# Experts' layers on four banks and two alternating pairs of banks; the last attention group on other banks

**Profiler page.** The page is one execution under the profiler, slowest core; times in us unless marked ns, Lnnn a source line. Parts: engine busy times, 40 slices in busy tenths (PEclk is TensorE's granted clock), DMA queues, the critical chain, the costliest instruction groups (busy, mean ns, idle before and its releaser), DMA issues.

```text
span 350.1 us, 10940 instructions
## 1 busy us (share of the span) xinstructions
PE 333.8 (95%) x4767; PEld 218.9 (63%) x4767; DVE 184.4 (53%) x300; ACT 164.8 (47%) x294; POOL 57.2 (16%) x129
## 2 busy tenths in 40 slices
PE   8899999989999999999997999996999999999993
PEld 4478998977777777777765767653544435444531
DVE  0322338645355656544556445552756667667673
ACT  1222464444445555454465435533565657445631
POOL 0000020404222232223302121100201101110100
PEclk9699999999999999999999999998999999999998
DMA  8999880010000000000000400000000700000001
GB/s 216 405 391 368 351 341 25 3 33 2 4 2 3 2 4 2 3 2 5 2 2 2 112 16 3 2 2 0 2 0 3 144 19 21 30 32 2 30 32 60
DMA packets 10626, 23.41 MB, mean 67 GB/s; under 512 B 4892, under 2 KB 7236, under 8 KB 9556
## 3 DMA queue, kind: packets, MB, share of 16 engines
q1 hardware_dynamic: 8098, 21.56, 17.7%
q10 hardware_dynamic: 2482, 1.16, 1.4%
HBM read 20.58 MB, written 2.13 MB: 65 GB/s over the span
## 4 chain that ended last, share of the span: by engine, by line
PE 89%; DVE 5%; DMA 3%; issue 1%; ACT 1%; SPq 0%; ACTq 0%; DVEq 0%
PE bank L709 87%; DMA x_sb<-in_x 3%; PE bank L1036 2%; DVE rstd L522 1%; DVE s_t L486 1%; DVE h2w L650 1%; DVE o_sb L514 1%; DVE x_t L524 0%; ACT w_t L356 0%; PE bank L886 0%; ACT std L369 0%; SPq L184 0%; DVE y_sb L658 0%; DVE var L664 0%; DVE o_ln L673 0%
## 5 line engine op out<-in xcount | busy, mean ns | idle before, releaser
L356 ACT ACTIVATE w_t<-bank 128x512 f32<-128x512 f32 x64 | 34.7, 595 | 59.5 <-PE bank L709 59.4
L709 PE MATMUL bank<-x_sb,a_w 64*64 64x256 f32 (+1 forms) x1024 | 58.8, 380 | 0.9 <-DMA x_sb<-in_x 0.9
L650 DVE SCALAR_TENSOR_TENSOR h2w<-bank,nb,w_bc 128x512 f32<-128x512 f32 x64 | 45.1, 746 | 25.5 <-PE bank L709 25.1
L709 PEld LDWEIGHTS bank<-x_sb,a_w 64*64 64x64 f32 x1024 | 48.3, 136 | 10.2 <-issue 2.4
L514 DVE TENSOR_TENSOR o_sb<-bank,dup 128x512 f32<-128x512 f32 x64 | 41.1, 684 | 24.4 <-PE bank L709 24.3
L709 PE MATMUL bank<-h,w_s 64*64 64x512 f32 x256 | 43.9, 594 | 0.4 <-DVE h2w L650 0.4
L709 PE MATMUL bank<-x_t,w_s 64*64 64x512 f32 x256 | 41.9, 603 | 0.0
L425 ACT ACTIVATE h<-bank,scb 128x512 f32<-128x512 f32 x32 | 24.9, 778 | 32.7 <-PE bank L709 32.7
L486 DVE COPY s_t<-bank 64x256 f32<-64x256 f32 x32 | 19.6, 612 | 37.9 <-PE bank L709 37.6
L332 ACT ACTIVATE s_t<-bank 64x256 f32<-64x256 f32 x32 | 19.9, 623 | 41.1 <-PE bank L709 40.8
L344 ACT ACTIVATE q_sb<-bank 128x512 f32<-128x512 f32 x64 | 34.9, 607 | 4.0 <-PE bank L709 4.0
(11 more groups left out here) (102 smaller groups left out, 339.6 us busy)
## 6 DMA issues: line engine op xcount, KB each, us to landing
x_sb<-in_x SPq DMA_DIRECT2D x8, 1152.0 KB, 9.2
x_sb<-in_x SPq DMA_DIRECT2D x8, 896.0 KB, 11.8
w_bc<-w_dram SPq DMA_DIRECT2D x4, 512.0 KB, 7.0
result<-o_ln SPq DMA_DIRECT2D x8, 256.0 KB, 2.1
g_bc<-in_L_ffn_g ACTq DMA_DIRECT2D x1, 256.0 KB, 15.2
s_bc<-in_L_ffn_v ACTq DMA_DIRECT2D x1, 256.0 KB, 15.5
wg<-in_L_tok_W ACTq DMA_DIRECT2D x2, 72.0 KB
wg<-in_L_tok_W SPq DMA_DIRECT2D x2, 72.0 KB
```

The source lines that it names most:

```text
L356: nc.scalar.activation(dst, bank[w_bank[j]][:, :].rearrange("p (k h t) -> p k h t", k=2, h=HP), ACT.Copy).then_inc(w_done, 1)
L650: nc.vector.scalar_tensor_tensor(h2w[:, n % 2, j, ep, :], bank[z2_ring[i % 3]][:, :], nb2[:, ep:ep + 1], w_bc[:, ep, cols], ALU.max, ALU.m ...
L709: return nc.tensor.matmul(o, lhs_t, rhs, start=start, stop=stop, skip_group_check=True)
```

**Old kernel.**

| | before |
|---|---|
| median of 3 runs | 351.6 us (349.92 to 353.42) |
| the profiled execution's own time | 351.93 us |
| its span | 350.1 us |
| TensorE busy | 333.8 us (95%) |
| VectorE / ScalarE / GpSimd busy | 184.4 / 164.8 / 57.2 us |

**Computes.**

```python
# x: (8, 64, 128, 64); patches of 16 with stride 8, edge padded; h: (8, 1024, 64)
h = rfft(patches) as [real, imag] @ W.T
qs = einsum('bti,hij->bhtj', h, Q);  es = einsum('hij,buj->bhui', E, h)
r  = einsum('bhtu,bhui->bti', tril(einsum('bhtj,buj->bhtu', qs, h)), es)
x1 = layernorm(h + r)
w  = softmax(mean(x1, axis=0) @ Wr + br)                 # gates, one row per token
a  = relu(bn1(einsum('bfd,edh->bfeh', x1, W1) + b1))     # layer 1
a  = relu(bn2(einsum('bfeh,ehk->bfek', a, W2) + b2))     # layer 2
y  = einsum('bfeh,ehd->bfed', a, Wo) + bo                # layer 3
out = layernorm(x1 + einsum('bfed,fe->bfd', y, w))
```

**Modification.** It lays out the banks anew. In the experts layer 1 turns through four banks; layer 2 takes one of two pairs of banks per step, and layer 3, the output rows, the logits and the gate rows of the second half take the pair whose turn it is. The last attention group's outputs go to the bank `f_bank`, and VectorE copies them out (`last_rows`) and takes one of its `w_t` copies (`last_values`). Token unit 7 goes to banks 6 and 7, and the token rows of group 2 stand ahead of unit 6 on TensorE. Four warming matmuls stand ahead of the first token unit instead of two.

```diff
     q_bank, p_bank, w_bank, r_bank, f_bank = (0, 1), (2, 3), (4, 5), 6, 7
-    z1_ring, z2_ring, y_bank, t_bank = (0, 1, 2), (3, 4, 5), 6, 7
+    z1_ring = (0, 1, 2, 3)
+    pairs_of_banks = ((4, 5), (6, 7))
...
     g_own, g_done = sem("g_own"), sem("g_done")
+    x1_raw = sem("x1_raw")
     lg_mm, lg_done, lg_max, lg_sub, ex_done, ex_sum, ex_rec, gate_done = [
...
+    def out_bank(m):
+        return f_bank if m == NG - 1 else r_bank
...
     def unit_bank(u):
-        return (2, 4)[u % 2]
+        return 6 if u == NU - 1 else (2, 4)[u % 2]
+    def turns(s):
+        return s + max(0, (s - 2) // EP) + (s > 8) + (s > 12)
+    def z2_bank(s, j):
+        return pairs_of_banks[turns(s) % 2][j]
+    def y_banks(n):
+        return pairs_of_banks[(turns(EP * n + 1) + 1) % 2]
+    def gate_bank(s):
+        return pairs_of_banks[(turns(s) + 1) % 2][0]
+    t_last, y_last = pairs_of_banks[(turns(NS - 1) + 1) % 2]
+    t_end = pairs_of_banks[turns(NS - 1) % 2][0]
+    def t_bank(n):
+        return t_end if n == NF - 1 else t_last if n == NF - 2 else y_banks(n + 2)[0]
+    def y_bank(n):
+        return y_last if n == NF - 1 else y_banks(n + 1)[1]
...
         def values(m, xx):
             hh = 2 * m + xx
-            for j in range(2):
+            for j in range(1 if hh == 2 * NG - 1 else 2):
                 act.wait_ge(w_mm, 2 * hh + j + 1)
...
         def hidden1(s):
                 rows = scb[:, :, 0, :] if j == 0 else swp[:, :, :]
-                nc.scalar.activation(h1[:, s % 2, j, :], bank[z1_ring[(2 * s + j) % 3]][:, :], ACT.Relu,
+                nc.scalar.activation(h1[:, s % 2, j, :], bank[z1_ring[(2 * s + j) % 4]][:, :], ACT.Relu,
                                      bias=rows[:, 1, ep:ep + 1], scale=rows[:, 0, ep:ep + 1]).then_inc(h1_done, 1)
...
                 root(NG - 1)
-            if s == 5:
+            if s == 6:
                 exponent(1)
             if s == 12:
-                bias_rows(1, y_bank)
+                bias_rows(1, gate_bank(12))
             if n >= 2 and ep == 1:
...
                 out_root(n - 2)
-            if s == NS - 2:
-                out_square(NF - 2)
-            if s == NS - 1:
-                out_root(NF - 2)
+        out_square(NF - 2)
+        out_root(NF - 2)
         out_square(NF - 1)
...
         def normalize(m):
             dve.wait_ge(rstd_done, m + 1)
-            nc.vector.tensor_tensor(x1_t[:, p, tok(c)], bank[r_bank][:, 0:GT], rstd[:, :],
-                                    ALU.mult).then_inc(x1_done, 1)
+            src = bank[r_bank][:, 0:GT] if m < NG - 1 else x1_t[:, p, tok(c)]
+            nc.vector.tensor_tensor(x1_t[:, p, tok(c)], src, rstd[:, :], ALU.mult).then_inc(x1_done, 1)
...
+        def last_values():
+            m = NG - 1
+            dve.wait_ge(w_mm, 4 * NG)
+            dve.wait_ge(r_mm, m - 1)
+            dst = w_t[:, m % 2, 1, :, 128:256].rearrange("p h (k t) -> p k h t", k=2)
+            nc.vector.tensor_copy(dst, bank[w_bank[1]][:, :].rearrange("p (k h t) -> p k h t", k=2,
+                                                                       h=HP)).then_inc(w_done, 1)
+        def last_rows():
+            m = NG - 1
+            dve.wait_ge(r_mm, NG)
+            dve.wait_ge(sq_done, NG)
+            nc.vector.tensor_copy(x1_t[:, m % PAIRS, tok(m // PAIRS)], bank[f_bank][:, 0:GT]).then_inc(x1_raw, 1)
         for m in range(NG):
...
                 output_biases()
+            if m == NG - 1:
+                last_values()
             if m >= 1:
...
         def hidden2(s):
                     dve.wait_ge(y_mm, n - 1)
-                nc.vector.scalar_tensor_tensor(h2w[:, n % 2, j, ep, :], bank[z2_ring[i % 3]][:, :], nb2[:, ep:ep + 1],
+                nc.vector.scalar_tensor_tensor(h2w[:, n % 2, j, ep, :], bank[z2_bank(s, j)][:, :], nb2[:, ep:ep + 1],
                                                w_bc[:, ep, cols], ALU.max, ALU.mult).then_inc(h2w_done, 1)
...
             if s == 0:
+                last_rows()
                 dve.wait_ge(w_loaded, 32)
...
             hidden2(s)
-            if s == 0:
+            if s == 2:
+                dve.wait_ge(x1_raw, 1)
                 normalize(NG - 1)
-            if s == 4:
-                logits(1, y_bank)
-            if s == 6:
+            if s == 5:
+                logits(1, y_banks(1)[0])
+            if s == 7:
                 gates(1)
             if s == 8:
-                gate_rows(1, y_bank)
+                gate_rows(1, gate_bank(8))
             if n >= 2 and ep == 1:
...
                 residual(n - 1)
-            if s == NS - 2:
-                out_variance(NF - 2)
-            if s == NS - 1:
-                out_scale(NF - 2)
+        out_variance(NF - 2)
+        out_scale(NF - 2)
         residual(NF - 1)
...
         def tokens(u):
             pe.wait_ge(x_loaded[p % 2][half], 32 * (p // 2 + 1))
-            if u >= 2:
+            if u == NU - 1:
+                pe.wait_ge(st_done, 3)
+                pe.wait_ge(par_done, 1)
+                pe.wait_ge(state_done, 2)
+            elif u >= 2:
                 pe.wait_ge(t_act, u - 1)
...
         def inter(m, xx):
             else:
-                pe.wait_ge(t_act, NU)
-                pe.wait_ge(t_dve, NU)
+                pe.wait_ge(t_act, NU - 2)
+                pe.wait_ge(t_dve, NU - 2)
             pe.wait_ge(g_done, 2 * m + 2)
...
         def outputs(m):
             pe.wait_ge(w_done, 4 * m + 4)
-            if m:
+            if m == NG - 1:
+                pe.wait_ge(state_done, NG)
+                pe.wait_ge(st_done, NG)
+            elif m:
                 pe.wait_ge(x1_done, m)
...
                 for j in range(2):
-                    mm(bank[r_bank][ROWS[j], 0:GT], e_c[:, j, hp, :], w_t[:, m % 2, j, hp, :], start=(hp == 0),
+                    mm(bank[out_bank(m)][ROWS[j], 0:GT], e_c[:, j, hp, :], w_t[:, m % 2, j, hp, :], start=(hp == 0),
                        stop=False)
...
         def variance(m):
             pe.wait_ge(sq_done, m + 1)
+            if m == NG - 1:
+                pe.wait_ge(x1_done, m)
             for j in range(2):
...
         def state(m):
             pe.wait_ge(st_done, m + 1)
+            if m == 2:
+                pe.wait_ge(t_act, NU)
+                pe.wait_ge(t_dve, NU)
             for k in range(KC):
...
-        keep_clock(2)
+        keep_clock(4)
         pe.wait_ge(a_act, 2)
...
         state(1)
-        tokens(6)
         token_rows(2)
+        tokens(6)
         tokens(7)
...
         def layer1(s):
                 i = 2 * s + j
-                if i >= 3:
+                if i >= 4:
-                    pe.wait_ge(h1_done, i - 2)
+                    pe.wait_ge(h1_done, i - 3)
                 for e2 in range(2):
-                    last = mm(bank[z1_ring[i % 3]][ROWS[e2 ^ j], :], w1_s[ROWS[j], 2 * ep + e2, :],
+                    last = mm(bank[z1_ring[i % 4]][ROWS[e2 ^ j], :], w1_s[ROWS[j], 2 * ep + e2, :],
                               x1_t[ROWS[j], p, FT * c2:FT * c2 + FT])
...
         def layer2(s):
-            ep = s % EP
+            n, ep = s // EP, s % EP
             if s == 0:
                 pe.wait_ge(w2_ready, 1)
-                pe.wait_ge(state_done, NG)
                 pe.wait_ge(w_done, 4 * NG)
+            if s == 1:
+                pe.wait_ge(x1_done, NG - 1)
+                pe.wait_ge(x1_raw, 1)
+                pe.wait_ge(std_done, NG)
             for j in range(2):
                 pe.wait_ge(h1_done, i + 1)
-                if i >= 3:
-                    pe.wait_ge(h2w_done, i - 2)
+                if n and ep == 3 and j == 0:
+                    if n == 1:
+                        pe.wait_ge(lg_done, 2)
+                    else:
+                        pe.wait_ge(o_ready, n - 1)
+                elif n and ep == 3:
+                    pe.wait_ge(y_done, n)
+                elif (n and ep == 2) or s in (9, 13):
+                    pe.wait_ge(h2w_done, i - 1)
+                elif s >= 2:
+                    pe.wait_ge(h2w_done, i - 3)
                 for e2 in range(2):
-                    last = mm(bank[z2_ring[i % 3]][ROWS[e2], :], w2_s[ROWS[e2 ^ j], 2 * ep + e2, :],
+                    last = mm(bank[z2_bank(s, j)][ROWS[e2], :], w2_s[ROWS[e2 ^ j], 2 * ep + e2, :],
                               h1[ROWS[e2 ^ j], s % 2, j, :])
...
         def layer3(n):
-            if n == 0:
-                pe.wait_ge(lg_done, 2)
-            else:
-                pe.wait_ge(y_done, n)
-            if n == 1:
-                pe.wait_ge(gt_done, 2)
-            if n == 2:
-                pe.wait_ge(wbo_done, 2)
+            pe.wait_ge(h2w_done, 2 * (EP * n + EP) + 2 if n < NF - 1 else 2 * NS - 2)
             for ep in range(EP):
...
         def out_rows(n):
             pe.wait_ge(y_done, n + 1)
-            if n:
+            if n == 0:
+                pe.wait_ge(gt_done, 2)
+            elif n == 1:
+                pe.wait_ge(wbo_done, 2)
+            elif n < NF - 2:
```

(36 more changed lines are left out.)

**Estimate beforehand.** TensorE, busy 95% of the span, was taken to set the time, through its waits and granted clock. Sum: 351.6 + 4.1 + 2.9 + 3.4 + 1.2 - 2.6 - 1.7 - 2.7 = 356.2 us, range 352.3 to 359.8.

**Outcome.** Slower: a run takes 1.9% more time than it did.

The changed kernel takes 358.1 us (median of four runs, 356.9 to 358.8) against 351.0 us for the kernel before (median of four runs too): a ratio of 1.0189 between the means, with a 95% interval of 1.0128 to 1.0251. Its profiled execution took 358.4 us, with a span of 356.6 us.

A forecast was written before the change was run, and what follows sets the result against it.

The forecast's parts named there:

- 4.1 us idle for the copy of state 1: Token rows of group 2, ahead of unit 6: TensorE idles 4.1 us, from 60.7 until VectorE's state copy ends at 64.8.
- 2.9 us more for unit 7: Before token unit 7: TensorE waits 2.9 us more for VectorE's token-row copy, made after its 2.46 us of unit-6 copies.
- two drops of the clock, 3.4 us: TensorE's early waits: two drops to a lower clock, each losing 1.7 us, 3.4 us in all.
- the 1.7 us of clock comes back: Last attention group: with its 2.6 us wait gone, the 1.7 us lost to lowered clock is regained.
- 1.2 us for the warming matmuls: Kernel start: two more warming matmuls push the first tokens back, an estimated 1.2 us net.
- 2.6 us of wait removed for the last group: Last attention group: outputs no longer wait for the normalisation of the group before, a gain of 2.6 us.
- 0.45 us per round: Experts: new banks return about 0.45 of about 0.6 us lost per round, 2.7 us over six rounds.
- the rings of three: Experts: rings of three delay layers 1 and 2, losing about 0.6 us per round.
- The microsecond that the prediction kept for a new wait: Logits: their new wait may take a microsecond of the experts' gain again.

**Why the prediction was right: the early order costs more than the banks give.**

The forecast was 356.2 us, between 352.3 and 359.8, and the kernel took 358.1. The main cause is the order of the token units. With that order put back, and unit 7's banks and waits with it, the changed kernel took 346.9 us, 0.987 of the kernel before; the same part alone, on the kernel before, took 362.7 us, 1.033 of it.

The step "4.1 us idle for the copy of state 1" held: 4.12 us in the trace. In the kernel before, unit 6 stood between TensorE's work on state 1 and the token rows and hid VectorE's copies and batch-norm steps. The step "2.9 us more for unit 7" held too: 3.07 us, and with VectorE's copy of the token rows moved ahead of unit 6's copies it went to nothing and the kernel took 353.3 us. Unit 7 needs that copy because its new banks, 6 and 7, hold the token rows; whether the order costs this second wait with unit 7 on its old banks was not run.

The step "two drops of the clock, 3.4 us" was right in kind and wrong as a sum of two certain things. The changed kernel's profile shows one drop, worth 1.7 us, behind the 4.12 us of idle time: the token rows and unit 6 took 9.3 us there, and 7.6 with the first wait filled by warming matmuls. The 3.07 us left the clock up. With the new order alone, on the kernel before, both waits lowered it, for 2.7 and 2.9 us, and with the first wait filled the second one did, for 1.7. Over all profiles the waits of 4.1 us lowered the clock three times of three, those of 3.1 us twice of three, the 2.6 us for the last normalisation once of two, and the 2.2 us for the gates twice of eight. In these few profiles a drop is a chance, and the longest wait never escaped it. What decides a single case stayed open.

For the same reason the step "the 1.7 us of clock comes back" took a chance for a certainty: the kernel before lost 1.4 us there in its profile (3.39 us against 1.95 for the same outputs) and nothing in the run with the new order alone. And a term was missing: the gate wait, which the change doesn't touch, lowered the clock in the changed kernel's profile and cost 1.6 us from there to the experts.

The step "1.2 us for the warming matmuls" came out at 1.1 in the two profiles, but these matmuls alone don't explain it. Where the clock held at the start, TensorE was done with state 1 at 58.7 to 58.9 us with two matmuls or four, since with two it waited for `x` for 1.5 us or more; where it fell, it was done at 60.7 us with two and at 60.1, 61.8 and 62.1 with four, so one profile with four was ahead of the one with two. The Trainium skill, in "TensorE: Matmul & The Clock Gate", section "What's actually happening", says that how many matmuls run slowly at a kernel's start differs from run to run. These profiles agree: the three warming matmuls that stand first took from 4.4 to 5.5 us in the eight of them. What moved state 1 was a fall of the clock behind them, near 9 us, in four of the eight.

The step "2.6 us of wait removed for the last group" held, since the wait is gone. The step "0.45 us per round" held at 0.44 (11.81 to 11.37), but over the five rounds from the first output rows to the sixth and not over six: 2.3 us instead of 2.7. Its reason, the rings of three, is shown for layer 1: with that layer alone back on three banks a round took 11.56 us. The other 0.25 us are left for layer 2. The microsecond that the prediction kept for a new wait was needed, though not only for the logits: to the first output rows the changed kernel takes 0.7 us more, in a stretch where ScalarE loads a table for 1.28 us between two of its layer-1 steps and TensorE then waits for it. In the kernel before, the load ran while TensorE was busy with layer 3. An estimate of its price is 1.2 us: the stretch took 12.5 us, and the same stretch of a later round 10.7, and in the kernel before the first stretch is longer than a later one by 0.6. The Trainium skill, in "ScalarE: Activation LUTs", section "What ACT_TABLE_LOAD costs", gives about 1283 ns for the load, and the trace agrees.

The size then splits as follows. In the two traces the early stage costs 10.4 us, against a forecast of 11.6: 1.1 by the start, 7.2 by the two waits, 1.7 by the clock and 0.4 beside it; the gate wait's clock adds 1.6; the last group and the experts give back 5.6, against 7.0. That is 6.4 us, and 7.1 between the medians. The sum of the forecast was 4.6. It came out low since the gains were 1.4 us short and the gate wait's 1.6 us weren't in it, while the early stage cost 1.2 us less than forecast. These misses offset in part, so that the figure came so near is partly luck: had both waits lowered the clock for the 2.7 and 2.9 us seen with the new order alone, the time would have been near 362 us, by an estimate (358.1 + 1.0 + 2.9), and outside the range.

**What to carry to other kernels.**

On engines that never pass a waiting instruction, read for each instruction moved forward which copy it needs and where that copy stands in the other engine's order: here one line moved ahead of 7 us of independent work, and a unit put on the banks where that line's result lies, cost more than all the new banks gave. A buffer freed in one stage is worth its ring's stalls, 0.44 us per round here, and that gain was real once the move was undone. Where waits of two to four microseconds are left, count the clock behind each as a chance with a price and not as a constant, and compare stages between traces before comparing whole times.

**What the runs showed of the hardware.**

The same wait of 2.2 us (gates) was followed by a full clock in six profiles and by 0.70 to 0.72 over about the next 6 us in two, for 1.6 us of time. The wait of 3.1 us was followed by 1.00 in one profile and 0.50 in two; unit 7 behind it took 6.70 us in the one, 8.39 and 9.56 in the others. The mean clock of a run goes with its time: the kernel before took 348.9 us at 0.998 and about 352 us at 0.982 to 0.988. The clock is not all of its spread: at 0.988 it took between 349.9 and 352.1 us.

The start of the kernel tells beforehand whether the clock falls near 9 us, in all eight profiles: where the three warming matmuls that stand first (six records) took 4.43 to 5.16 us, it fell (0.50 to 0.59 over 9 to 12 us), and where they took 5.28 to 5.49 us, it held. Why was not looked into. TensorE's warming matmuls in the changed kernel, where the clock fell:

```profile
1.45 4.44 PE L756 MATMUL bank<-warm 128*128 128x512 f32 x6 [1.45 <-DVE warm L496]
...
9.01 6.63 PE L756 MATMUL bank<-warm 128*128 128x512 f32 x8
```

In the kernel with the first early wait filled, where it held, the same two groups took 5.28 and 3.70 us.

The column PEclk reads 1.00 from 0 to 6 us in every profile, but the six records there took 0.74 to 0.92 us each, where eight later ones took 0.46 us each with the clock up and 0.83 with it at 0.50. So they ran at the lower level for most of their time, and the column doesn't show it.
